# First attention: the second norm between the last root steps and key/query splits stored once, then copied; experts: dispatch of one chunk interleaved with the matrices of the chunk before

## The diff under test

First attention: the norm of the two tiles of `xn` is issued between the root's steps 7, 8 and 9; `turned_out` moves ahead of the split and takes the batch that has been normed in the same step. The split writes the high and the low half once, for q and k together, and two f16 copies make the second set, behind one more wait. Experts: one flat sequence of 42 steps, with no loops. Step i runs the front of batch i and, nine steps later, one of eight pieces of its chunk's back: two steps of first matrices, two of second matrices, four of the way back. The transposes of `h` (batch i) and of the choice (batch i-1) share a bank and one ACT copy; `turn(i)` waits for the choice of batch i-1. The second matrices share four banks with the dispatch; the turns back share two banks with the first matrices. `slots` holds sent and then given rows, in two buffers; the weights' slot order is set-major, so that the result copies write runs of eight.

```diff
@@ attention_0, vector @@
-                nc.vector.tensor_copy(qstack[p][:, :, 0:4:2, :], twice(0))
-                nc.vector.tensor_copy(kstack[p][:, :, 0:2, :], twice(1)).then_inc(hi_done, 1)
+                nc.vector.tensor_copy(part(p, 0), normed()).then_inc(hi_done, 1)
...
-                nc.vector.tensor_tensor(qstack[p][:, :, 1:4:2, :], twice(0), qstack[p][:, :, 0:4:2, :], ALU.subtract)
-                nc.vector.tensor_tensor(kstack[p][:, :, 2:4, :], twice(1), kstack[p][:, :, 0:2, :], ALU.subtract).then_inc(stacks_done, 1)
+                nc.vector.tensor_tensor(part(p, 1), normed(), part(p, 0), ALU.subtract).then_inc(lo_done, 1)
+            def double(n, p):
+                dve.wait_ge(lo_done, n + 1)
+                nc.vector.tensor_copy(stack[p][:, 1, :, 2:4, :], stack[p][:, 1, :, 0:2, :])
+                nc.vector.tensor_copy(stack[p][:, 0, :, 3:1:-1, :], stack[p][:, 0, :, 0:2, :]).then_inc(stacks_done, 1)
...
-                if next_:
-                    turned_out(b + 2, p)
...
-                newton_of(7, 8, 9)
+                newton_of(7)
                 if ahead:
-                    norm_2b(b + 3)
+                    norm_2b(b + 3, 0)
+                newton_of(8)
+                if ahead:
+                    norm_2b(b + 3, 1)
+                newton_of(9)
                 if next_:
                     scale(b + 2)
                     gate_sums(b + 2)
+                if ahead:
+                    turned_out(b + 3, 1 - p)
+                if next_:
                     split_high(b + 2, p)
                     split_low(b + 2, p)
+                    double(b + 2, p)
@@ experts_0, tensor @@
+            def turn(i):
+                wait(pe, turned_done, i)
+                if front(i - 1):
+                    wait(pe, takenT_done, i)
+                    ...transposes of takenT into B_TAKEN
+                if front(i):
+                    wait(pe, h_done, i + 1)
+                    ...transposes of h into B_HT
...
+            def send(i):
+                wait(pe, turned_done, i + 1)
+                wait(pe, sent_done, i - 1)
+                wait(pe, given_dve, seconds_before_send(i))
+                wait(pe, given_act, seconds_before_send(i))
...
+            def second_matrices(m, r, sends):
+                wait(pe, relued_done, m * ROUNDS + (r + 1))
+                wait(pe, sent_done, sends)
+                wait(pe, given_dve, m * ROUNDS + r)
+                wait(pe, given_act, m * ROUNDS + r)
...
+            for i in range(STEPS):
+                m, s = back(i)
+                before, at = back(i - 1)
+                if i <= B:
+                    turn(i)
+                if at in QUARTERS:
+                    hand_back(before, 2 * (at - 4) + 1, min(i, B))
+                if s in (0, 1):
+                    first_matrices(m, 2 * s)
+                    first_matrices(m, 2 * s + 1)
+                if s in (2, 3):
+                    second_matrices(m, 2 * (s - 2), min(i - 1, B))
+                if s in QUARTERS:
+                    turn_back(m, 4 * (s - 4))
+                    turn_back(m, 4 * (s - 4) + 1)
+                if front(i):
+                    score(i)
+                if front(i - 1):
+                    send(i)
+                if s in (2, 3):
+                    second_matrices(m, 2 * (s - 2) + 1, min(i, B))
+                if s in QUARTERS:
+                    turn_back(m, 4 * (s - 4) + 2)
+                    turn_back(m, 4 * (s - 4) + 3)
+                    hand_back(m, 2 * (s - 4), min(i + 1, B))
@@ results_out @@
-                slots = slice(r * EB * NS_ + s, (r + 1) * EB * NS_, NS_)
-                last = copy(given[:, :, slots].rearrange("p g e -> p e g"), given_banks(r)[s].rearrange("p (e g) -> p e g", g=CG))
+                slot = s * NE + r * EB
+                last = copy(given[m % 2][:, :, slot:slot + EB], B_SLOTS[s].rearrange("p (e g) -> p g e", g=CG))
```

More of the change, by code:

```diff
@@ L218, in attention_0 @@
     gate_k, gate_q = sb("gate_k", [P, TT * H]), [sb(f"gate_q{i}", [P, TT, D]) for i in range(2)]
-    qstack = [sb(f"qstack{i}", [P, TT * H, 4, HD], F16) for i in range(2)]
-    kstack = [sb(f"kstack{i}", [P, TT * H, 4, HD], F16) for i in range(2)]
+    stack = [sb(f"stack{i}", [P, 2, TT * H, 4, HD], F16) for i in range(2)]
     qT = [sb(f"qT{i}", [P, G, T], F16) for i in range(2)]
@@ L586, in norm_2a, with norm_2b @@
                 moments_of(n, stats2, moments2, stats2_done, moments2_done, xn_done)
-            def norm_2b(n):
-                wait(dve, turned, n)
-                standardise(n, lambda t: h[:, t, :], xn, moments2, rstd2, rstd2_done, xn_done)
+            def norm_2b(n, t):
+                if t == 0:
+                    wait(dve, turned, n)
+                    dve.wait_ge(rstd2_done, n + 1)
+                ins = nc.vector.tensor_scalar(xn[:, t, :], h[:, t, :], moments2[:, t, 0:1], rstd2[:, t:t + 1], ALU.subtract, ALU.mult)
+                if t == TT - 1:
+                    ins.then_inc(xn_done, 1)
             def turned_out(n, p):
@@ L806, in experts_0 @@
     h = [sb(f"h{i}", [P, TT, D]) for i in range(HB)]
-    hT = [sb(f"hT{i}", [P, T]) for i in range(2)]
+    hT_taken = [sb(f"hT_taken{i}", [P, 2 * T]) for i in range(2)]
     best = sb("best", [P, T // GT])
-    takenT = sb("takenT", [P, CB_, T])
-    taken = sb("taken", [P, TT, SLOTS])
-    sent = sb("sent", [P, SLOTS, CG])
+    takenT = sb("takenT", [P, 2 * CB_, T])
+    slots = [sb(f"slots{i}", [P, SLOTS * CG]) for i in range(2)]
     inner = [sb(f"inner{i}", [P, EB, CG]) for i in range(2)]
     relued = [sb(f"relued{i}", [P, EB, CG]) for i in range(ROUNDS)]
-    given = sb("given", [P, CG, SLOTS])
     givenT = [sb(f"givenT{i}", [P, TG, D]) for i in range(4)]
@@ L817, in experts_0 @@
     unread = sb("unread", [P, 1])
+    sent = [s[:, :].rearrange("p (s g) -> p s g", g=CG) for s in slots]
+    given = [s[:, :].rearrange("p (g s) -> p g s", s=SLOTS) for s in slots]
     bank = [psum[:, 512 * i:512 * (i + 1)] for i in range(8)]
+    B_HT, B_TAKEN = bank[0][:, 0:T], bank[0][:, T:2 * T]
+    B_SCORE, B_OUT = bank[1][:, 0:T], bank[1][:, T:2 * T]
+    B_TURN, B_SLOTS = bank[2:4], bank[4:8]
     w_loaded, mod_loaded, gates_loaded = dram["experts_loaded"], sem("mod_loaded"), sem("gates_loaded")
@@ L832, in experts_0, with front, back, seconds_before_send @@
     TB_ = CB_ * TT
[L834 to L850, removed]
+    LAG = CB_ + 1
+    STEPS = B + LAG + 1
+    QUARTERS = range(4, 8)
+    def front(n):
+        return 0 <= n < B
+    def back(i):
+        u = i - LAG
+        return divmod(u, CB_) if 0 <= u < B else (None, None)
+    def seconds_before_send(i):
+        u = i - LAG
+        m, s = divmod(u, CB_)
+        return ROUNDS * m + (0, 0, 1, 3, 4, 4, 4, 4)[s] if 0 <= u < B else (0 if u < 0 else ROUNDS * NCHUNK)
+    def handed_before_score(i):
+        u = min(max(i - LAG, 0), B)
+        return CB_ * (u // CB_) + 2 * max(0, u % CB_ - 4)
+    def tiles(n):
+        return X[:, n * TT:(n + 1) * TT, :]
+    def rows_of(n, row, count):
+        return dram["table"][n:n + 1, row:row + count, :].rearrange("o r d -> (o r d)").partition_broadcast(P)
     with nc.Block() as block:
@@ L854, in _ @@
         def _(sp):
[L855 to L865, removed]
-                for j in range(CB_):
[L867 to L878, removed]
+            def load(n):
+                wait(sp, mod_loaded, 16 * n)
+                wait(sp, h_done, n - HB + 1)
+                sp.dma_start(mod_norm[n % HB][:, :, :], rows_of(n, ROW_CB0, 2)).then_inc(mod_loaded, 16)
+            def load_gates(m):
+                wait(sp, delta_done, m * CB_)
+                for j in range(CB_):
+                    sp.dma_start(gates[:, j, :], rows_of(m * CB_ + j, ROW_GB0, 1)).then_inc(gates_loaded, 16)
@@ L880, in _ @@
+            for n in range(HB):
+                load(n)
+            load_gates(0)
+            for n in range(HB, B):
+                if n % CB_ == 0 and n >= 3 * CB_:
+                    load_gates(n // CB_ - 2)
+                load(n)
+            for m in range(NCHUNK - 2, NCHUNK):
+                load_gates(m)
         @block.tensor
         def _(pe):
[L882 to L887, removed]
-                last.then_inc(turned, 1)
@@ L890, in score @@
[L890 to L895, removed]
-                                 start=False, stop=True).then_inc(logits_psum, 1)
[L898 to L911, removed]
+            def turn(i):
+                wait(pe, turned_done, i)
+                if front(i - 1):
+                    wait(pe, takenT_done, i)
+                    for t in range(TT):
+                        last = nc.tensor.transpose(B_TAKEN[:, t * P:(t + 1) * P], takenT[:, (i - 1) % (2 * CB_), t * P:(t + 1) * P],
+                                                   ident[:, :])
+                if front(i):
+                    wait(pe, h_done, i + 1)
+                    for t in range(TT):
```

(255 more changed lines are left out.)

111 lines of the change are left out of this document (38 added, 73 removed).

## The program it belongs to

```python
# first layer: attention without softmax, 16 heads of 8
x_norm = layernorm(h) * gamma + beta
q, k = l2_normalize(x_norm @ w_q), l2_normalize(x_norm @ w_k); v = h @ w_v      # by head
resonance = 0.5 + 0.5 * tanh((q @ k.T - 0.27) * 15)
fused = (resonance * gate_q[..., :, None] * gate_k[..., None, :]) @ v
x = x + ga * (fused @ w_o + b_o)
# first layer: experts; each of 32*4 slots takes the best of every group of 32 tokens
h = layernorm(x) * (1 + cb) + sb
logits = einsum('bgtd,des->bgtes', h grouped by 32, controller) + tie
perm = logits == max over t(logits)
dispatched = einsum('bgtd,bgtes->bgesd', h, perm)
inner = relu(einsum('bgesd,desf->bgesf', dispatched, f1) + bias)
out = einsum('bgesd,bgtes->bgtd', einsum('bgesf,esfd->bgesd', inner, f2), perm)
x = x + gb * out
# second layer: softmax attention with rope, then a gated feed-forward net with ternary weights
```

## Where the time went without the edit

| | |
|---|---|
| median of 3 | 1460.92 us (1458.93 to 1463.24) |
| profiled execution, its own time | 1462.04 us |
| its span in the profile | 1460.0 us |
| busy over the span | PE 85%, DVE 75%, ACT 65%, POOL 36% |
| mean granted TensorE clock | 0.916 of full speed |
| first attention, steady part (100 to 400 us) | PE 86%, DVE 91%, ACT 84%; clock 1.00 |
| experts | 446.66 us (first instruction) to about 724.3 us (last `e_delta`) |

### One profiled run, no edit

How to read it: one execution, slowest core, us unless ns; L and a number is a source line. 1 busy time by engine, 2 the same in 40 slices (tenths; PEclk the granted TensorE clock), 3 DMA queues, 4 the chain that set the end, 5 groups by cost and what they waited for, 6 DMA issues and landing times. The chain is left out here.

```text
span 1460.0 us, 39907 instructions
## 1 busy us (share of the span) xinstructions
PE 1246.1 (85%) x13658; PEld 845.9 (58%) x13658; DVE 1090.6 (75%) x2971; ACT 949.6 (65%) x1308; POOL 526.1 (36%) x739
## 2 busy tenths in 40 slices
PE   2588888888885787787769999999937999999998
PEld 1345555555543667575635555555515877777776
DVE  2789999999965565655679999999746677777763
ACT  0388888888882534444428888888845666676675
POOL 1233333333321021211223333333304665565553
PEclk7699999999997797878769999999968999999999
DMA  3411111111001110100020000000000000000000
GB/s 81 149 35 34 32 32 32 32 32 32 25 9 47 29 36 11 45 3 16 2 91 17 12 14 14 14 11 14 12 3 1 8 15 7 14 14 14 7 15 23
DMA packets 44749, 37.82 MB, mean 26 GB/s; under 512 B 5008, under 2 KB 43472, under 8 KB 44144
## 3 DMA queue, kind: packets, MB, share of 16 engines
q1 hardware_dynamic: 44656, 36.56, 8.7%
HBM read 32.21 MB, written 4.34 MB: 25 GB/s over the span
## 5 line engine op out<-in xcount | busy, mean ns | idle before, releaser
L1960 ACT ACTIVATE a_probs<-psum_all 128x1024 f32<-128x1024 f32 x256 | 248.0, 1022 | 88.0 <-PE psum_all L1875 88.0
L474 ACT ACTIVATE probs<-psum_all,biases 128x1024 f32<-128x1024 f32 x256 | 270.9, 1113 | 45.8 <-PE psum_all L385 45.0
L2348 PE MATMUL psum_all<-ffn_hi,weights_r 128*128 128x512 f32 x704 | 286.5, 407 | 9.9 <-POOL ffn_lo L2308 5.7
L2348 PE MATMUL psum_all<-ffn_lo,weights_r 128*128 128x512 f32 x704 | 280.4, 398 | 0.0
L2308 POOL TENSOR_TENSOR ffn_lo<-ffn_full,ffn_hi 128x512 fp32r<-128x512 f32 x144 | 189.6, 1325 | 128.2 <-ACT ffn_hi L2433 87.6
L2348 PEld LDWEIGHTS psum_all<-ffn_hi,weights_r 128*128 128x128 f32 x704 | 133.6, 190 | 51.4 <-DVE ffn_full L2563 9.2
L2348 PEld LDWEIGHTS psum_all<-ffn_lo,weights_r 128*128 128x128 f32 x704 | 134.1, 190 | 28.6
L398 PE MATMUL psum_all<-probs,vpad 128*32 128x257 f32 x2048 | 140.4, 392 | 0.3 <-ACT probs L474 0.3
L1889 PE MATMUL psum_all<-a_probs,vpad 128*32 128x256 f32 x2048 | 137.0, 385 | 0.1
L2445 ACT ACTIVATE ffn_full<-psum_all,scales 128x512 f32<-128x512 f32 x128 | 88.2, 689 | 71.6 <-PE psum_all L2348 71.3
L2308 DVE TENSOR_TENSOR ffn_lo<-ffn_full,ffn_hi 128x512 fp32r<-128x512 f32 x64 | 55.0, 859 | 81.9 <-ACT ffn_hi L2448 81.9
(11 more groups left out here) (222 smaller groups left out, 2752.9 us busy)
## 6 DMA issues: line engine op xcount, KB each, us to landing
a_mod_gate<-modulation_table SPq DMA_DIRECT2D x64, 128.0 KB, 2.9
a_mod_norm<-modulation_table SPq DMA_DIRECT2D x32, 128.0 KB, 3.0
X<-in_x SPq DMA_DIRECT2D x32, 128.0 KB, 2.8
f<-in_f SPq DMA_DIRECT2D x2, 2048.0 KB, 10.1
e_mod_norm<-modulation_table SPq DMA_DIRECT2D x32, 128.0 KB, 2.9
out<-X SPq DMA_DIRECT2D x16, 256.0 KB, 2.3
e_gates<-modulation_table SPq DMA_DIRECT2D x32, 64.0 KB, 2.7
weights<-in_h SPq DMA_DIRECT2D x2, 1024.0 KB, 8.0
```

The costliest lines, as they stand in the source:

```text
L474: nc.scalar.activation(probs[:, c % 4, :, :, 0:T].rearrange("p r k q -> p (r k) q"), SC[c % 2].rearrange("p (a q) -> p a q", q=T), ACT.Tan ...
L1960: nc.scalar.activation(probs[:, c % 4, :, :, :].rearrange("p r k q -> p (r k q)"), SC[c % 2], ACT.Exp, scale=float(np.float32(1.0) / np.sq ...
L2348: ins = nc.tensor.matmul(dst, weights[:, w0:w0 + P], part[layer][:, k, :], start=first and i == 0, stop=last and i == len(parts) - 1)
```

## Measured

New time over old: 0.9699, so faster.

The median of four executions each falls from 1459.93 to 1416.31 us, ratio 0.9699 with a 95% interval of 0.967 to 0.9727. The profiled execution took 1419.94 us, its span is 1418.1 us.

| stage | before | after | difference |
|---|---|---|---|
| start to the first experts instruction | 446.7 us | 418.8 us | -27.9 |
| experts, to the end of the last residual add | 278.4 us | 264.3 us | -14.1 |
| rest | 734.9 us | 735.0 us | 0.1 |

A forecast was written before the change was run, and what follows sets the result against it. The prediction took DVE to bound the first attention and a chain of hand-overs the experts; 1461 - 33 (attention) - 12 (experts) = 1416 us, likely range 1386 to 1440 us.

The forecast's parts named there:

- 33 and 12 us less: Whole kernel: net gains forecast for the first attention (33 us) and the experts (12 us).
- The order in the attention: First attention: the norm ahead of the split lets PE start earlier, ending DVE's wait before the values, 32 x 1.0 = 32 us.
- The split: First attention: one f32 pass, but two added f16 copies and one more wait; 0.1 to 0.4 us less a step, 3 to 13 us.
- What comes back: First attention: transposes of xn have less to hide behind; some 0.2 us of waiting per step may return, 6 us.
- The experts' sum: Experts: 42 us to fill, three full chunks of 62 us, 43 us to drain: 271 us against 278.
- a higher clock: Experts: a higher clock may take 5 us more off the counted 271 us.
- The fill: Experts: filling the interleaved sequence, with the shorter copies, counted at some 42 us.
- Three full chunks: Experts: the steps between fill and drain, counted at 62 us a chunk against 66.4 us before.
- the drain: Experts: emptying the interleaved sequence after the full chunks, counted at 43 us.
- The experts' cause: Experts: interleaving fills PE's waits, and result copies fall from 1239 towards 692 ns, about 1.1 us in each of 16 rounds.

## Afterwards

### Why the prediction was right, and in which terms it was not

The kernel went from 1459.93 to 1416.31 us, two thirds of it in the first attention (27.9 us of the span) and one third in the experts (14.1 us). The main cause is that in the attention the transposed norm now leaves DVE ahead of the split (19.2 us), then the shorter result copies of the experts (10.9 us). The forecast was 33 and 12 us less, 1416 us in all. With the attention's part alone the kernel took 1433.09 us and its experts as long as before (278.0 us), so the parts add. In the attention the wait for PE went and the split shortened, as forecast; that the total came out within 1 us is luck, since the attention gained 5 us less than forecast, the experts 2 us more, and the kernel before measured 1 us less than the 1461 us that the sum began with.

**The order in the attention.** The forecast said that the transposed norm, put ahead of the split, ends DVE's wait of about 1.0 us a step for PE's projections. That was right: with the norm taken out at the old place again, and all else as in the changed kernel, the wait was back in every step (24.7 us from 100 to 400 us, 24.6 before, none after) and the kernel took 1439.57 us; the attention ended 19.2 us later.

**The split.** Estimated at 0.1 to 0.4 us less a step, measured 0.41 (2.00 to 1.59 us), at the upper edge, since each of the two f16 copies takes only 0.29 us.

**What comes back.** The forecast put 0.2 us a step behind PE's transposes of xn. That was the wrong engine and too small: the transposed copy waits for nothing in the steady part, but DVE now waits 0.33 and 0.21 us a step for two roots of POOL, some 17 us in 32 steps instead of 6. The first of these waits stands open because the wait for PE no longer covers it: with the norm back at its old place it was gone. The second comes from the new place of xn between the root steps: with xn behind the last root step it was gone. Of 1.0 + 0.41 us, about 0.9 are left. This is the term by which the 33 us were too many. The place of xn between the root steps earns nothing that shows: with xn behind the last root step the kernel took 1416.3 us.

**The experts' sum.** 271 us were counted, less 5 for a higher clock; 264.3 were measured. The fill was right (42 us counted, 42.1 measured). Three full chunks were counted at 62 us and took 60.9, 58.1 and 55.5 (11.5 us less in sum), the drain at 43 and took 47.7, at a granted clock of 0.71. The 5 us for a higher clock did not come: it was 0.79 over the experts before and 0.81 after.

**The experts' cause.** The forecast let interleaving, which should fill PE's waits, and shorter copies share one sum; the runs part them. With the attention's part in all four, the experts took:

| experts, us | chunk after chunk | interleaved |
|---|---|---|
| result copies as before (1231 and 1313 ns) | 278.0 | 286.8 |
| result copies in runs of eight (685 ns) | 267.1 | 264.3 |

The copies are the main cause here: 10.9 us with no interleaving at all (1420.9 us). In the interleaved order the same copies are worth 22.5 us, since second matrices and dispatch share four banks and each copy between them lies open. Interleaving with the old copies costs 8.8 us: PE's idle time stays (67.0 and 67.5 us), and PE is busy 8.3 us longer with the same matmuls, at a mean granted clock of 0.77 against 0.79. With the short copies interleaving does fill PE's waits, by 10.9 us (61.9 to 51.0 us idle), but PE's busy time grows by 8.1 us, so it is only 2.8 us ahead by single traces; the timed ratios, 0.9727 (0.9708 to 0.9746) against 0.9699 (0.967 to 0.9727), do not part the two.

**Where the interleaving's gain went.** PE waits 0.57 and 1.23 us around the dispatch that follows a chunk's first round of second matrices, and after these waits the granted clock falls from 1.00 to about 0.5, that is from 2.4 to 1.2 GHz: twelve of the sixteen rounds take 3.4 to 3.7 us instead of 2.01. With transposes that nothing reads in those waits the rounds stayed at 2.01 to 2.05 us, the experts' clock rose from 0.81 to 0.96, the experts fell from 264.3 to 239.2 us and the kernel to 1393.8 us. The Trainium skill, TensorE: Matmul & The Clock Gate, section "A second HAM failure mode: psum-queue depth-cycling", describes, for a bf16 kernel, short waits between groups of matmuls, as PSUM banks cycle, that make the clock swing between its two levels; this trace agrees, with 3.69 us against 2.01 for the same 64 matmuls. Whether such filling would help the chunk-after-chunk order as much was not tried.

### What to carry to other kernels

Where an engine that bounds a stage waits for another's answer, look at what it does between having the input and sending it: work that nobody waits for yet (here a split of 1.6 to 2.0 us) belongs behind the hand-over. Before interleaving two phases, count the buffers that they share: a copy that drains a shared one lies on the path (the shorter copies were worth 22.5 us here with the banks shared, 10.9 us without), so shorten the copies first. When PE's rounds of equal work take two different times, compare the granted clock before looking for a wait; filling short waits with transposes that nothing reads was worth 25 us of the experts' stage here.

### What the runs showed of the hardware

- A copy of 128x512 f32 from PSUM takes DVE 685 ns and ACT 589 ns when it writes runs of eight, 1313 and 1354 ns when every element lands 512 bytes from the last, though it then reads PSUM in sequence. The Trainium skill, Vector Engine (DVE) Microarchitecture Reference, section "Measured stream behaviour on trn2", says that the engine streams at its full rate as long as elements come in runs of at least two adjacent words, and loses rate when the destination steps at each element; DVE's numbers here agree (1.3 and 2.6 ns an element, fixed cost included), and ACT's show the same loss.
- An f16 copy of 512 elements within SBUF takes 0.29 us on DVE, the cast from f32 of as many 0.42 us.
- Waits of PE of 0.57 and 1.23 us, with 0.73 us of matmuls between them, were followed by the granted clock at half (0.53, then 0.50); where only a wait of 0.58 us was left and the rest was filled with transposes whose result nothing reads, the next round still took 2.01 us.
